# Local attention stack: token shift by DMA, mask in place in PSUM, weights in 128 KB parts, a new order

## The chip, the cores and the metric

One Trainium2 chip, all 8 cores, one program. The metric is the device time in microseconds of the slowest core. Core 2b and core 2b+1 share batch b: each works out all 1024 rows of the first stages and 640 rows (5 tiles of 128) of the last one.

## What is computed

Four sequences of 1024 tokens by 128 channels go through: layer norm and causal attention (16 heads of 64), an fp8-rounded projection, layer norm and full attention with rotary embedding (16 heads of 8), and then a stack of 6 layers, each of which is local attention followed by a feed-forward network. The change lies in that stack. Cut to what matters:

```python
def shift_tokens(t):                       # second half of the channels comes from the token before
    a, s = jnp.split(t, 2, -1)
    s = jnp.pad(s, ((0, 0), (1, 0), (0, 0)))[:, :-1]
    return jnp.concatenate([a, s], -1)
for l in range(6):
    q, k, v = split(shift_tokens(x) @ Wqkv[l])          # 128 -> 3 * 1024, 16 heads of 64
    q, k = rotary(l2norm(q) * q_scale), rotary(l2norm(k) * k_scale)
    sim = einsum(q, k) * 8                              # each window of 32 sees itself and the one before
    sim = where(mask, -max, sim); x = softmax(sim) @ v @ Wo[l] + x
    h = layernorm(shift_tokens(x)) @ W1[l] + b1         # 128 -> 2 * 341
    x = a * gelu(gate) @ W2[l] + b2 + x
```

All of it is float32.

## The kernel before, in words

`build` runs its phases one after the other: load, norm, causal attention, turn, norm, full attention, `local_phase` (the stack), output. The weights of the stack's first two layers come in during `full_attention_phase` (L949 to L952); those of layer l+1 during layer l.

**The stack's stream.** `local_phase` handles 6 layers x 5 tiles = 30 tiles in one stream, n = 5 l + t. The work of a tile is cut into pieces with names, and each engine has a list of them by hand: LO_TENSOR, LO_SCALAR, LO_VECTOR, LO_POOL (L1211 to L1225). `stream` walks a list once in every iteration c and runs piece (name, off) for tile n = c + off, so at any time some five tiles are under way, and tile n of one layer has to be finished before tile n+5, the same rows a layer later, can begin (L1517). Engines meet by semaphores alone; each works its list strictly in order. I call one pass of the list a step.

**The pieces of a tile, in the order of its data.** TensorE X (transpose of the tile, L1518), ScalarE XC (two half copies that do the first token shift, by writing the second half one column on, L1713 and L1714), TensorE Q0, K0, Q1, K1 (L1525), V0, V1 (L1530); ScalarE SQ (squares, L1718), VectorE ROT (rotary products, three instructions, L1638 to L1640) and SUM (sums of squares, L1644), GpSimd RA, CL, NW, U (rotary sum, norm, unit vectors), TensorE TQ, TK (transposes, L1535), ScalarE CTQ, CTK (copies); TensorE S0, S1 (scores, 64 small matmuls each, L1552) into PSUM banks 0 and 1; VectorE MS (adds the mask, PSUM to the SBUF tile diff, L1649), SM (row maximum L1656 and subtraction L1658, both in SBUF); ScalarE EX (exponential, L1739); TensorE T0, T1, ScalarE CT; VectorE DN (sum and reciprocal); TensorE Z0, Z1 (64 small matmuls each, L1572); VectorE NZ; TensorE TZ, ScalarE CZ; TensorE O (projection, L1587); VectorE MID (adds the residual into y_mid, L1678).

Then the feed-forward network. TensorE SH (L1595 to L1597) makes the shifted rows in PSUM by three products: identity times the first half, a matrix with ones beside its diagonal times the second half, and a matrix that brings the last row of the tile before. VectorE ST (statistics, L1681 and L1683), GpSimd RT (L1453, L1455), VectorE NO (normalizes from PSUM, L1687), TensorE F (transpose, L1600), ScalarE FC (L1758), TensorE HG and HA (L1607), ScalarE G (gelu, between two table loads, L1762 to L1765), VectorE PR (L1693), TensorE E (L1612), VectorE OUT (L1698) into y_in, from which X of tile n+5 reads.

**PSUM.** Banks 2 to 7 are shared: LO_BANK names each piece's bank, and `bank_free` makes a piece wait for whoever reads what the piece before it left in that bank. Banks 0 and 1 hold the scores alone; S0 waits for MS of the tile before (masked_done).

**DMA.** SyncE issues ten DMAs a tile that bring V into blocks of 64 keys (vblocks, L1400 to L1403), after V's copies and after Z of two tiles before. ScalarE issues the weights of layer l+1 when it does tile t = 1 of layer l: Wqk of 1024 KB and Wv of 512 KB behind SQ3 (L1275, L1276), Wo of 512 KB behind CZ1 (L1281), W1, W2 and b2 behind G (L1286 to L1289).

Of the kernel before, what the change touches and what calls it, by code (L numbers as in the profile page):

```python
# [873 lines left out]
def full_attention_phase(nc, keep):  # L874
# [12 lines left out]
    with ExitStack() as ctx:  # L887
# [49 lines left out]
        with nc.Block() as block:  # L937

            @block.sync
            def _(sp):  # L940
# [214 lines left out]
def build(nc, dram, out):  # L1155
    with ExitStack() as ctx:
# [28 lines left out]
        with ExitStack() as c1:  # L1185
# [19 lines left out]
CLEARS, CONSTANTS, WF_DMAS = 4, 4, 4  # L1205
# [9 lines left out]
LO_SCALAR = [("CV1", -1), ("XC", 0), ("EX", -2), ("SQ1", 0), ("CTQ0", -1), ("CZ1", -3), ("CT0", -2), ("SQ0", 0), ("SQ2", 0),
             ("CTK0", -1), ("SQ3", 0), ("CTK1", -1), ("CTQ1", -1), ("CZ0", -3), ("FC", -4), ("RN", 0), ("CT1", -2),
             ("G", -4), ("CV0", 0)]

LO_VECTOR = [("NO", -13), ("SUM1", -9), ("ROT0", -9), ("SUM2", -9), ("SUM0", -9), ("SUM3", -9), ("ROT2", -9), ("ROT3", -9),
             ("MS", -10), ("PR", -13), ("SM", -10), ("OUT", -13), ("MID", -12), ("NZ1", -11), ("NZ0", -11), ("ST", -12),  # L1220
             ("DN", -10), ("ROT1", -8)]
# [24 lines left out]
class LocalOperands:  # L1246


    def __init__(self, m, dram):
# [14 lines left out]
        self.shift = m.sb("lo_shift", [P, 2, P])  # L1264
# [7 lines left out]
    def load_projections(self, eng, l):  # L1272

        s = l % 2
        eng.dma_start(self.wqk[s][:], self.dram["Wqk"][l]).then_inc(self.wqk_loaded[s], 16)  # L1275
        eng.dma_start(self.wv[s][:], self.dram["Wv"][l]).then_inc(self.wv_loaded[s], 16)  # L1276

    def load_output(self, eng, l):

        s = l % 2  # L1280
        eng.dma_start(self.wo[s][:], self.dram["Wo"][l].rearrange("(k p) e -> p k e", p=P)).then_inc(self.wo_loaded[s], 16)  # L1281

    def load_feed_forward(self, eng, l):
# [14 lines left out]
def local_phase(nc, keep):  # L1298


    with ExitStack() as ctx:
# [4 lines left out]
        b1, ln, tables, mask, shift = lo.b1, lo.ln, lo.tables, lo.mask, lo.shift  # L1306
# [17 lines left out]
        row_max = m.sb("lo_row_max", [P, 2 * PAIRS])  # L1324
# [8 lines left out]
        stats = m.sb("ff_stats", [P, 2, 6])  # L1333
# [24 lines left out]
        vb_loaded = each("vb_loaded")  # L1358
# [7 lines left out]
        sh_mm, stats_done, mv_done, var_done, rstd_done, xn_done = (S(x) for x in ("sh_mm", "stats_done", "mv_done", "var_done", "rstd_done", "xn_done"))  # L1366
# [18 lines left out]
        with nc.Block() as block:  # L1385

            @block.sync
            def _(sp):
                sp.wait_ge(cleared, CLEARS)

                def load_blocks(l, t, n):


                    k = n % 2
                    for g in range(2):
                        sp.wait_ge(v_copied[g], n + 1)
                    at_least(sp, z_mm, n - 1)
                    for h in range(2):
                        o = LOC_HD * h
                        sp.dma_start(vblocks[k][o:o + WINDOW, 0], vrows[1 - k][P - WINDOW:P, h]).then_inc(vb_loaded[k], 16)  # L1400
                        sp.dma_start(vblocks[k][o + WINDOW:o + 2 * WINDOW, 0], vrows[k][0:WINDOW, h]).then_inc(vb_loaded[k], 16)
                        for b in range(1, BLOCKS):
                            sp.dma_start(vblocks[k][o:o + 2 * WINDOW, b], vrows[k][WINDOW * (b - 1):WINDOW * (b + 1), h]).then_inc(vb_loaded[k], 16)  # L1403
# [482 lines left out]
```

## Time and profile before

| what | value |
|---|---|
| median of 3 runs | 1129.3 us (1128.83 to 1142.61) |
| the profiled execution's own time | 1127.99 us |
| its span, slowest core (core 7) | 1126.2 us |
| spans of all cores | 1103.3 to 1126.2 us |
| TensorE busy, core 7 | 1027.3 us, 91% |
| VectorE, ScalarE, GpSimd busy | 797.7, 673.3, 441.9 us |

The span is from the first to the last instruction of one core; the device's own time is 1.8 us more. A row of a time line reads: start in us, duration in us, engine, line, operation, output <- inputs, shape, count, and in brackets how long the engine was idle just before and what ended that. "PEld" is the weight load of TensorE, which runs beside its matmuls. "issue" means that nothing in the profile was being waited for. A float32 matmul is two instructions, so counts are twice the calls in the code. "SPq" and "ACTq" are DMAs issued by SyncE and ScalarE.

### The profile page before, as it was taken

What the parts mean: (1) busy time and instruction counts of PE and PEld (TensorE: products, weight loads), DVE (VectorE), ACT (ScalarE), POOL (GpSimd) and SP (SyncE); (2) the same over time, 40 slices, a digit from 0 to 9 for tenths busy, and PEclk for the clock granted to TensorE, in tenths of its full rate; (3) what the DMA queues carried; (4) which work ended last, traced back from release to release, by engine and by line L of the source; (5) the groups of instructions that cost most, each with busy time, mean ns of one, the idle gap of its engine ahead of it and who ended that gap; (6) DMA issues with size and microseconds to landing.
All of it is one profiled execution on the core that took longest, in us unless ns stands there. A gap on an engine that the chain in (4) does not pass through costs nothing. (4 is left out here: it accounts for less than half of the span.)

```text
span 1126.2 us, 37834 instructions; the slowest of 8 cores (1103.3 to 1126.2 us)
## 1 busy us (share of the span) xinstructions
PE 1027.3 (91%) x15461; PEld 709.6 (63%) x15461; DVE 797.7 (71%) x1511; ACT 673.3 (60%) x1312; POOL 441.9 (39%) x621
## 2 busy tenths in 40 slices
PE   1899999999984899999789999989989999999995
PEld 0477677767763443333457677767767777777785
DVE  4355556555656558883599879878868898898962
ACT  1455555555541128877456757767757776767763
POOL 2000000000003212213488766758666767767640
PEclk9999999999997769999799999989989999999997
DMA  4000000000000700000121414331332242332210
GB/s 104 1 2 2 2 2 2 2 2 2 2 2 10 226 29 1 1 2 1 38 77 47 127 40 96 81 112 47 91 115 77 61 146 56 87 84 54 78 40 13
DMA packets 37671, 55.28 MB, mean 49 GB/s; under 512 B 6526, under 2 KB 19196, under 8 KB 36732
## 3 DMA queue, kind: packets, MB, share of 16 engines
q1 hardware_dynamic: 29588, 42.10, 14.2%
q10 hardware_dynamic: 7912, 10.75, 3.0%
q8 instruction: 125, 2.05, 0.8%
q14 instruction: 46, 0.38, 0.1%
HBM read 21.04 MB, written 0.33 MB: 19 GB/s over the span
## 5 line engine op out<-in xcount | busy, mean ns | idle before, releaser
L1417 POOL TENSOR_TENSOR lo_rot<-lo_by_cos,lo_by_sin 128x512 f32<-128x512 f32 x120 | 170.7, 1433 | 72.0 <-DVE lo_by_sin L1640 70.9
L1525 PE MATMUL lo_ps<-lo_wqk,lo_xT 128*128 128x512 f32 x240 | 128.8, 622 | 6.1 <-ACT lo_xT L1714 3.6
L1101 DVE TENSOR_REDUCE fa_row_max<-fa_ps 128x1 f32<-128x512 f32 x160 | 104.3, 687 | 34.8 <-PE fa_ps L1017 33.3
L743 POOL TENSOR_SCALAR n_var<-n_meanvar 128x4 f32<-128x4 f32 x2 | 0.5, 226 | 322.8 <-DVE n_meanvar L696 322.8
L518 DVE TENSOR_REDUCE ca_neg_max<-ca_ps 128x2 f32<-128x256 f32 (+3 forms) x64 | 86.9, 1357 | 54.6 <-PE ca_ps L466 54.6
L1440 POOL TENSOR_TENSOR lo_unit<-lo_rot,lo_rnorm 128x1024 f32<-128x1024 f32 x60 | 119.8, 1996 | 4.3
L572 ACT ACTIVATE ca_prob<-ca_ps,ca_neg_max 128x256 f32<-128x256 f32 (+7 forms) x128 | 93.9, 740 | 39.7 <-DVE ca_neg_max L518 39.7
L1136 ACT ACTIVATE fa_prob<-fa_ps 128x640 f32<-128x640 f32 x128 | 83.8, 712 | 22.3 <-PE fa_ps L1031 18.5
L1535 PEld LDWEIGHTS lo_ps<-ident,lo_unit 128*128 128x128 f32 x480 | 58.4, 142 | 49.3 <-issue 32.1
L475 PE MATMUL ca_ps<-ident,ca_prob 128*128 128x128 f32 x576 | 86.9, 278 | 1.8 <-ACT ca_prob L572 1.1
L1638 DVE TENSOR_TENSOR lo_by_cos<-lo_ps,lo_tables 128x512 f32<-128x512 f32 x120 | 80.5, 670 | 9.4 <-ACT lo_square L1718 9.4
L488 PE MATMUL ca_ps<-ca_val,ca_probT 128*64 128x64 f32 x2304 | 81.2, 225 | 1.4 <-ACT ca_colT L564 0.7
L463 PE MATMUL ca_ps<-ca_colT,ca_rowT 64*128 64x512 f32 (+3 forms) x384 | 79.3, 517 | 1.7 <-ACT ca_prob L572 1.7
L581 ACT COPY ca_probT<-ca_ps 128x512 f32<-128x512 f32 (+1 forms) x80 | 43.5, 543 | 62.1 <-PE ca_ps L475 56.6
L488 PEld LDWEIGHTS ca_ps<-ca_val,ca_probT 128*64 128x64 f32 x2304 | 72.4, 138 | 12.0 <-issue 6.6
L525 DVE COPY ca_probT<-ca_ps 128x512 f32<-128x512 f32 x80 | 50.6, 633 | 41.2 <-PE ca_ps L475 41.2
L1718 ACT ACTIVATE lo_square<-lo_ps 128x512 f32<-128x512 f32 x120 | 68.9, 601 | 16.1 <-PE lo_ps L1525 12.7
L1644 DVE TENSOR_REDUCE lo_sumsq<-lo_square 128x8 f32<-128x512 f32 x120 | 76.2, 678 | 0.0
L475 PEld LDWEIGHTS ca_ps<-ident,ca_prob 128*128 128x128 f32 x576 | 62.6, 141 | 14.0 <-issue 5.4
L1587 PEld LDWEIGHTS lo_ps<-lo_wo,lo_zT 128*128 128x128 f32 x480 | 60.8, 199 | 15.1 <-issue 14.7
L1535 PE MATMUL lo_ps<-ident,lo_unit 128*128 128x128 f32 x480 | 68.1, 275 | 1.9 <-DVE lo_by_sin L1640 1.2
L1552 PE MATMUL lo_ps<-lo_kT,lo_qT 64*32 64x64 f32 x3840 | 53.3, 225 | 12.2 <-issue 12.1
(185 smaller groups left out, 2256.8 us busy)
## 6 DMA issues: line engine op xcount, KB each, us to landing
lo_vblocks<-lo_vrows SPq DMA_DIRECT2D x180, 128.0 KB, 2.4
lo_vblocks<-lo_vrows SPq DMA_DIRECT2D x120, 64.0 KB, 2.1
lo_wqk<-in_Wqk ACTq DMA_DIRECT2D x4, 1024.0 KB, 5.1
lo_wqk<-in_Wqk SPq DMA_DIRECT2D x2, 1024.0 KB, 9.1
lo_wv<-in_Wv ACTq DMA_DIRECT2D x4, 512.0 KB, 7.0
lo_wo<-in_Wo ACTq DMA_DIRECT2D x4, 512.0 KB, 5.8
l_wqkv<-in_l_w SPq DMA_DIRECT2D x3, 512.0 KB, 13.2
lo_w<-in_W ACTq DMA_DIRECT2D x4, 341.0 KB
```

Source lines behind the costliest of these rows:

```text
L463: last = pe.matmul(sc[:, h, k:e], rowT[par][r, t * P:(t + 1) * P], colT[par][r, k:e], start=True, stop=(e < width_))
L475: last = pe.transpose(ps[:, T_BANK + g % 2, k * P:(k + 1) * P], prob[:, t % 2, h, j * P:(j + 1) * P], keep.ident[:])
L488: last = pe.matmul(bank[q, h * vd:(h + 1) * vd], probT[:, t % 2, 2 * j + h, q], val[par][:, j, h * vd:(h + 1) * vd], start=(j == 0 and h = ...
L518: dve.tensor_reduce(neg_max[:, t, :], sc[:, :, 0:(t + 1) * P], AX.X, ALU.max, negate=True).then_inc(max_done, 1)
L572: last = act.activation(prob[:, t % 2, h, 0:(t + 1) * P], sc[:, h, 0:(t + 1) * P], ACT.Exp, bias=neg_max[:, t, h:h + 1], accum_out=den[:, ...
L1101: dve.tensor_reduce(row_max[:, s, t, k, half:half + 1], shared(piece), AX.X, ALU.max).then_inc(reduced, 1)
L1136: act.activation(prob[:, j % 2, :, half * HALF_Q:(half + 1) * HALF_Q], ps[:, S_BANK + 2 * (u % 2):S_BANK + 2 * (u % 2) + 2, 0:HALF_Q], ACT ...
L1417: pool.tensor_tensor(rot[:, g].rearrange("p h d -> p (h d)"), by_cos[:, g], by_sin[:, g], ALU.add).then_inc(rot_done[g], 1)
L1440: pool.tensor_tensor(unit[:, a:b].rearrange("p c h d -> p (c h) d"), rot[:, a:b].rearrange("p c h d -> p (c h) d"), rnorm[:, s, 8 * a:8 * ...
L1525: pe.matmul(bank, tokens, wqk[ls][:, col:col + 512], start=True, stop=True).then_inc(qk_mm[c], 1)
L1535: last = pe.transpose(bank[:, j * P:(j + 1) * P], c[:, j * P:(j + 1) * P], keep.ident[:])
L1638: dve.tensor_tensor(oc, src, table(0, 0, LOC_HD), ALU.mult).then_inc(rot_parts[g], 1)
```

## The change

1. SH is gone, with its bank and the matrix `lo_shift`. In its place SyncE does SD behind MID: two DMAs from y_mid into a new SBUF tile `shifted` of [128, 64], of 127 rows by 256 bytes and of one row. ST takes two statistics (y_mid's first half, shifted) and joins them; NO is two instructions of 64 columns.
2. MS adds the mask in place, PSUM to PSUM; SM's maximum and subtraction read PSUM; S0 waits for SM of the tile before (diff_done) instead of MS.
3. The weights of a layer come in 20 parts of 128 KB or less, issued by SyncE, four a tile (W1, W2, W3, W0); ScalarE issues none. In full attention SyncE waits between the parts on the count of finished value products.
4. All lists are laid out anew, with one for SyncE, and banks given out anew.

```diff
-                for layer in range(2):
-                    lo.load_projections(sp, layer)
...
+                for k in range(2 * LOAD_PARTS):
+                    at_least(sp, pv_done, k)
+                    lo.load_part(sp, k // LOAD_PARTS, k % LOAD_PARTS)
...
+LO_TENSOR = [("T1", -3), ("K1", -1), ("F", -5), ("TZ0", -4), ("S0", -2), ("S1", -2), ("HG", -5), ("V0", -1), ("HA", -5),
+             ("O", -4), ("V1", -1), ("ZB", -3), ("E", -5), ("Z0", -3), ("Z1", -3), ("TQ0", -1), ("X", 0), ("TK0", -1),
+             ("T0", -2), ("K0", 0), ("Q0", 0), ("Q1", 0), ("TZ1", -3), ("TK1", -1), ("TQ1", -1)]
+LO_SCALAR = [("CZ1", -4), ("CTK1", -2), ("CTQ1", -2), ("SQ3", -1), ("CT1", -3), ("FC", -5), ("CZ0", -4), ("RN", -1),
+             ("G", -5), ("CV0", -1), ("CV1", -1), ("EX", -2), ("XC", 0), ("CTQ0", -1), ("CT0", -2), ("SQ1", 0), ("SQ0", 0),
+             ("CTK0", -1), ("SQ2", 0)]
+LO_VECTOR = [("ROT1", 0), ("NO", -4), ("ROT0", 0), ("SUM2", 0), ("SUM0", 0), ("SUM1", 0), ("SUM3", 0), ("ROT3", 0),
+             ("MS", -1), ("ROT2", 0), ("PR", -4), ("MID", -3), ("SM", -1), ("OUT", -4), ("NZ1", -2), ("ST", -3), ("NZ0", -2),
+             ("DN", -1)]
+LO_POOL = [("KP", -2), ("CL", -1), ("NW", -1), ("U0", -1), ("RA2", -1), ("RA3", -1), ("U1", -1), ("RT", -4), ("YB", -4),
+           ("RA1", 0), ("RA0", 0), ("TB", 0)]
+LO_SYNC = [("SD", -3), ("W1", -1), ("W2", -1), ("W3", -1), ("VB", 0), ("W0", 0)]
+LO_FIRST, LO_LAST = 0, STREAM - 1 + 5
+LO_BANK = {"F": 2, "HG": 2, "HA": 3, "V0": 4, "O": 7, "ZB": 6, "Z0": 2, "E": 3, "X": 3, "K0": 6, "TQ0": 5, "TZ1": 3, "Q0": 2,
+           "T0": 7, "Q1": 5, "TK0": 4, "K1": 3, "TK1": 7, "TQ1": 6, "V1": 5, "TZ0": 7, "T1": 4}
...
+    def load_part(self, eng, l, part):
+        s, kind, g = l % 2, part // 4, part % 4
+        if kind < 2:
+            cols, rows = slice(512 * g, 512 * (g + 1)), slice(HALF * kind, HALF * (kind + 1))
+            eng.dma_start(self.wqk[s][rows, cols], self.dram["Wqk"][l, rows, cols]).then_inc(self.wqk_loaded[s], 16)
...
+                    elif piece == "SD":
+                        sp.wait_ge(mid_done, n + 1)
+                        at_least(sp, xn_done, 2 * (n - 1))
+                        sp.dma_start(shifted[k][1:P], keep.y_mid[0:P - 1, 1 + t, HALF:]).then_inc(sh_loaded[k], 16)
+                        sp.dma_start(shifted[k][0:1], keep.y_mid[P - 1:P, t, HALF:]).then_inc(sh_loaded[k], 16)
+                    elif 0 < l < DEPTH - 1:
...
+                        lo.load_part(sp, l + 1, 4 * t + g)
...
-                        dve.tensor_tensor(diff[:].rearrange("p j h k -> p h j k"), scores,
+                        dve.tensor_tensor(scores, scores,
...
-                        dve.tensor_reduce(row_max[:], rows, AX.X, ALU.max).then_inc(max_done, 1)
+                        dve.tensor_reduce(row_max[:], scores, AX.X, ALU.max).then_inc(max_done, 1)
...
-                        dve.wait_ge(sh_mm, n + 1)
-                        dve.bn_stats(stats[:, s], bank_of("SH")[:, 0:P]).then_inc(stats_done, 1)
+                        dve.wait_ge(sh_loaded[s], 32 * (n // 2 + 1))
+                        dve.bn_stats(stats[:, s, 0], keep.y_mid[:, 1 + t, 0:HALF]).then_inc(stats_done, 1)
+                        dve.bn_stats(stats[:, s, 1], shifted[s][:]).then_inc(stats_done, 1)
```

## Rows read from the trace of the kernel before

**Rows 1.** The page's head.

```profile
span 1126.2 us, 37834 instructions; the slowest of 8 cores (1103.3 to 1126.2 us)
```

**Rows 2.** The transposes X of the 30 tiles, one line's instructions.

```profile
L1518 PE MATMUL lo_ps<-ident,y_in x30: 301/329/447, 542.2 to 1060.0; 128*128 128x128 f32 x30
```

**Rows 3.** Busy time of each engine in three steps of the stack.

```profile
core 7: us, PE busy (x) PEld busy (x) DVE busy (x) ACT busy (x) POOL busy (x), PEclk, DMA share, GB/s
634.10:656.30 22.20, 19.09 (x348) 14.30 (x344) 15.75 (x31) 13.08 (x25) 14.10 (x17) 0.92 0.39 121
...
767.90:785.40 17.50, 17.39 (x351) 13.25 (x342) 15.66 (x31) 13.10 (x25) 13.59 (x17) 1.00 0.24 63
821.80:846.10 24.30, 20.36 (x347) 15.15 (x342) 15.76 (x31) 13.08 (x25) 12.51 (x17) 0.86 0.37 111
```

**Rows 4.** Time line of TensorE in the plain step: X, SH, K0, next X.

```profile
767.93 0.33 PE L1518 MATMUL lo_ps<-ident,y_in 128*128 128x128 f32 x1
768.09 0.33 PE L1595 MATMUL lo_ps<-y_mid,ident 128*128 128x64 f32 x2
...
768.99 1.10 PE L1525 MATMUL lo_ps<-lo_wqk,lo_xT 128*128 128x512 f32 x2
...
785.44 0.33 PE L1518 MATMUL lo_ps<-ident,y_in 128*128 128x128 f32 x1
```

**Rows 5.** Time line of a step in which weights come in.

```profile
640.83 0.53 ACTq L1275 DMA_DIRECT2D lo_wqk<-in_Wqk  x1
...
648.48 0.85 PE L1552 MATMUL lo_ps<-lo_kT,lo_qT 64*32 64x64 f32 x35 [3.00 <-issue]
```

**Rows 6.** Time line of VectorE in the plain step, in part.

```profile
768.04 1.29 DVE L1672 TENSOR_TENSOR lo_zrows<-lo_ps,lo_rden 128x512 f32<-128x512 f32 x2 [0.30 <-PE lo_ps L1572]
769.24 0.29 DVE L1681 BATCH_NORM_STATS2 ff_stats<-lo_ps 128x6 f32<-128x128 f32 x1
...
772.58 0.40 DVE L1687 TENSOR_SCALAR ff_xn<-lo_ps,ff_meanvar,ff_rstd 128x128 f32<-128x128 f32 x1
...
779.60 1.23 DVE L1649 TENSOR_TENSOR lo_diff<-lo_ps,lo_mask 128x1024 f32<-128x1024 f32 x1 [0.46 <-PE lo_ps L1552]
...
781.52 1.20 DVE L1656 TENSOR_REDUCE lo_row_max<-lo_diff 128x16 f32<-128x1024 f32 x1
782.75 1.23 DVE L1658 TENSOR_TENSOR lo_diff<-lo_diff,lo_row_max 128x1024 f32<-128x1024 f32 x1
784.76 0.29 DVE L1698 TENSOR_TENSOR y_in<-lo_ps,ff_yb 128x128 f32<-128x128 f32 x1 [0.78 <-PE lo_ps L1612]
784.97 0.28 DVE L1678 TENSOR_TENSOR y_mid<-lo_ps,y_in 128x128 f32<-128x128 f32 x1
```

**Rows 7.** The page's DMA issues: KB each, us from issue to landing.

```profile
lo_vblocks<-lo_vrows SPq DMA_DIRECT2D x120, 64.0 KB, 2.1
lo_wo<-in_Wo ACTq DMA_DIRECT2D x4, 512.0 KB, 5.8
out<-xq SPq DMA_DIRECT2D x1, 320.0 KB, 2.5
```

**Rows 8.** DMA queue of ScalarE from 814 to 826 us.

```profile
q10 hardware_dynamic: 650, 0.59, 17.8%
```

**Rows 9.** DMA packets of 256 bytes, 346.9 to 347.6 us (cos, sin).

```profile
DMA packets 143, 0.03 MB, mean 46 GB/s; under 512 B 143, under 2 KB 143, under 8 KB 143
q1 hardware_dynamic: 143, 0.03, 20.8%
```

**Rows 10.** TensorE where Z0 and Z1 stand side by side.

```profile
579.46 0.69 PE L1572 MATMUL lo_ps<-lo_vblocks,lo_probT 64*32 64x64 f32 x44
581.18 1.07 PE L1572 MATMUL lo_ps<-lo_vblocks,lo_probT 64*32 64x64 f32 x84 [1.03 <-issue]
```

**Rows 11.** Time line of TensorE near the end.

```profile
1100.84 0.43 PE L1595 MATMUL lo_ps<-y_mid,ident 128*128 128x64 f32 x2
...
1111.55 0.41 PE L1595 MATMUL lo_ps<-y_mid,ident 128*128 128x64 f32 x2 [0.67 <-DVE y_mid L1678]
```

More of the change, by code:

```diff
@@ L1215 @@
[L1215 to L1221, printed above, removed]
@@ L1331, in local_phase @@
         zT = m.sb("lo_zT", [P, 2, QUAD * P])
-        stats = m.sb("ff_stats", [P, 2, 6])
+        stats = m.sb("ff_stats", [P, 2, 2, 6])
+        shifted = [m.sb(f"ff_shifted{k}", [P, HALF]) for k in range(2)]
         meanvar = m.sb("ff_meanvar", [P, 2, 2])
@@ L1389, in _, with do @@
                 sp.wait_ge(cleared, CLEARS)
-                def load_blocks(l, t, n):
+                def do(l, t, n, piece, g):
                     k = n % 2
[L1395 to L1403, printed above, removed]
@@ L1405, in _ @@
-                for n in range(STREAM):
-                    load_blocks(n // QT, n % QT, n)
+                    if piece == "VB":
+                        for h in range(2):
+                            sp.wait_ge(v_copied[h], n + 1)
+                        at_least(sp, z_mm, n - 1)
+                        for h in range(2):
+                            o = LOC_HD * h
+                            sp.dma_start(vblocks[k][o:o + WINDOW, 0], vrows[1 - k][P - WINDOW:P, h]).then_inc(vb_loaded[k], 16)
+                            sp.dma_start(vblocks[k][o + WINDOW:o + 2 * WINDOW, 0], vrows[k][0:WINDOW, h]).then_inc(vb_loaded[k], 16)
+                            for b in range(1, BLOCKS):
+                                sp.dma_start(vblocks[k][o:o + 2 * WINDOW, b], vrows[k][WINDOW * (b - 1):WINDOW * (b + 1), h]).then_inc(vb_loaded[k], 16)
+                    elif piece == "SD":
[4 more added lines that the diff above has]
+                    elif 0 < l < DEPTH - 1:
+                        if g == 0 and t < 2:
+                            for c in range(4):
+                                sp.wait_ge(qk_mm[c], QT * l)
+                        elif g == 0 and t == 2:
+                            for c in range(2):
+                                sp.wait_ge(v_mm[c], QT * l)
+                        elif g == 0 and t == 3:
+                            sp.wait_ge(o_mm, QT * l)
+                        elif g == 0:
+                            sp.wait_ge(e_mm, QT * l)
+                            sp.wait_ge(yb_done, QT * l)
+                        lo.load_part(sp, l + 1, 4 * t + g)
@@ L1536, in do @@
                         last.then_inc((tq_mm if piece[1] == "Q" else tk_mm)[g], 1)
-                    elif piece[0] == "S" and piece != "SH":
+                    elif piece[0] == "S":
                         if g == 0:
@@ L1588, in do @@
                         last.then_inc(o_mm, 1)
-                    elif piece == "SH":
-                        pe.wait_ge(mid_done, n + 1)
-                        if n == 0:
-                            pe.wait_ge(constants, 16 * CONSTANTS)
-                        now, before = keep.y_mid[:, 1 + t], keep.y_mid[:, t]
-                        pe.matmul(bank[:, 0:HALF], keep.ident[:], now[:, 0:HALF], start=True, stop=True)
-                        pe.matmul(bank[:, HALF:P], shift[:, 0], now[:, HALF:], start=True, stop=False)
-                        pe.matmul(bank[:, HALF:P], shift[:, 1], before[:, HALF:], start=False, stop=True).then_inc(sh_mm, 1)
                     elif piece == "F":
-                        pe.wait_ge(xn_done, n + 1)
+                        pe.wait_ge(xn_done, 2 * n + 2)
                         pe.transpose(bank[:, 0:P], xn[:], keep.ident[:]).then_inc(f_mm, 1)
@@ L1686, in do @@
                         at_least(dve, f_mm, n)
-                        dve.tensor_scalar(xn[:], bank_of("SH")[:, 0:P], meanvar[:, s, 0:1], rstd[:, s:s + 1], ALU.subtract, ALU.mult).then_inc(xn_done, 1)
+                        for c, rows in enumerate((keep.y_mid[:, 1 + t, 0:HALF], shifted[s][:])):
+                            dve.tensor_scalar(xn[:, HALF * c:HALF * (c + 1)], rows, meanvar[:, s, 0:1], rstd[:, s:s + 1], ALU.subtract, ALU.mult).then_inc(xn_done, 1)
                     elif piece == "PR":
```

91 lines of the change are left out of this document (33 added, 58 removed).

## Prediction

> **What bounds the kernel now.** I read the page's head first [rows 1], then where the stack lies: X of tile 0 starts at 542.2 and of tile 29 at 1060.0 [rows 2], so the stack is some 580 of 1126 us and everything ahead of it is touched by the change only in how weights are issued. Then the table by windows for single steps [rows 3]. In a plain step of 17.5 us TensorE is busy for 17.39, its clock is whole, VectorE is busy for 15.66, ScalarE 13.1, GpSimd 13.6: the plain step is TensorE's own work and nothing else. By the time line two X are 785.44 - 767.93 = 17.51 apart [rows 4]. The other steps in that table are 4.7 and 6.8 us longer, with 2 to 3 us less busy share and a clock of 0.92 and 0.86. From X of tile 6 at 634.1 (the window's start) to X of tile 29 there are 23 steps in 425.9 us; 23 x 17.51 is 402.7, so 23.2 us are lost in such steps, most of it in three of them, one for each of layers 1 to 3. The time line of the first shows where: ScalarE issues the 1024 KB of Wqk at 640.83, and 5 us later TensorE stands still for 3.00 us amid S1, between two matmuls of one group, waiting for nothing that a semaphore shows [rows 5]. I read this as TensorE's instructions arriving late, behind the weights, in the piece that uses up instructions fastest (64 matmuls and 64 weight loads in 0.8 us). The half clock after it, the rest of the 4.7, follows the standstill.
>
> **The change part by part.** I work against the profiled execution's 1127.99 us; the median is 1.3 us above.
>
> *SH goes.* From SH's first matmul to K0 it is 768.99 - 768.09 = 0.90 us of TensorE's line [rows 4]. A part of that is K0 waiting for ScalarE's two copies behind X; the new list puts TK0 and T0 (0.87 us) there, work that has to be done anyway. So TensorE's own step becomes 17.51 - 0.90 = 16.61 us, or down to 16.3 if S0 and S1, and Z0 and Z1, run a little faster side by side. I take 16.5.
>
> *VectorE's work* in a step, 15.66 [rows 3]. ST reads two halves: one more BN_STATS, from 0 (half the columns each) to 0.29. NO in two: one more instruction, 0 to 0.40 [rows 6]. I take +0.25 for both, as half the columns saves half the part that grows with them. SM's subtraction takes one wide operand in place of two from SBUF, the maximum reads PSUM: MS reads PSUM too, and with 1.23 it costs what they do [rows 6], so 0. MS writing PSUM is shown nowhere: from no change (1.23) to twice (2.46). I take no change, since VectorE reads PSUM at the price of SBUF. So 15.9 against 16.5: VectorE fits, with 0.6 to spare. That is the cover of every stall in VectorE's line from now on.
>
> *SD comes, and puts a DMA into a loop.* MID -> SD -> ST stands in VectorE's line, and ST waits with NZ0, DN, ROT1 and the next step behind it. Between MID and ST the list has SM 2.4, OUT 0.2 and NZ1 0.6 [rows 6], and everything else stands from ST to the next MID: 15.9 - 2.4 - 0.2 - 0.6 - 0.3 (MID) = 12.4 us. So the step can't be shorter than 12.4 + 0.3 + L, where L is from MID's end to ST's start. Price of L: the V block transfer of 64 KB, 32 rows of 2 KB, lands 2.1 us after issue [rows 7], which with 2 packets on each of 16 engines is nearly all fixed (about 1.9); the output transfer has 40 packets of 512 bytes on an engine, at 27 ns a packet some 1.1, and lands after 2.5, so its fixed part is only 1.3 to 1.4 [rows 7]. The data of SD depends on how many of the 16 DMA engines carry its 127 rows. Rows give a hint: the 650 packets of ScalarE's queue in the W1, W2, b2 load [rows 8] are 128 + 256 + 85 + 128 = 597 data packets (a row or 512 bytes each) and 53 others. A 128-row transfer has 16 of those others (one semaphore write an engine), so 53 = 16 + 16 + 5 + 16, and the transfer of 85 rows used 5 engines, the largest number up to 16 that divides 85. 127 has no divisor but 1: SD's large DMA would use one engine. A packet of 256 bytes takes 0.208 x 16 x 0.7 us / 143 = 16 ns [rows 9], so 127 of them 2.1 to 2.3 us on one. L is then 1.3 to 1.9 fixed + 2.2 + 0.2 for two semaphores, 3.7 to 4.3; I take 4.0. The ends: 2.2 if it is spread (2.0 + 0.2), and, at the rate of Wo (64 packets on an engine, landing 5.8, so (5.8 - 1.9) / 64 = 61 ns each [rows 7]), 1.9 + 7.7 + 0.2 = 9.8. The one I take is nearest to the packet's own size and free queue. At the head of the list SM, OUT and NZ1 cover 3.2 of the 4.0.
>
> The Trainium skill, "DMA: Bandwidth & Descriptors", section "Why a DMA increments its semaphore by 16 and not by 1", says that a transfer runs on the largest k up to 16 that divides the slowest dimension, and names 127 partitions as a case that gets 1. The 53 above agree with it; no row here shows 127. By a reader who takes the DMA to be spread, L would be 2.2 and the loop no bound at all.
>
> *The step* is the larger of 16.5 and 12.4 + 0.3 + 4.0 = 16.7, and two bounds so close don't mesh perfectly: I take 16.8. 23 x (17.51 - 16.8) = 16.3 us less.
>
> *Other waits of the new order*, laid along TensorE's 16.6 us: K0 0.9 behind X (ScalarE's copies take the same 0.9); T0 0.4 after EX at the earliest; F and TQ1, which take banks that ROT0 and ROT1 empty, 0.3 to 0.4 after these; all are covered, thinly. SyncE's queue: 2 for SD, 4 parts and 10 for V, each issue some 0.55 us, 9 of 16.8; V blocks are needed two steps later, so what is queued behind SD's wait loses nothing.
>
> *Weights in parts.* The three long steps lose what 1.5 MB at once cost. 384 KB at once (W1 to W3) is still a quarter of that, in 20 steps, near Z0 and Z1; but the step has 0.3 us of slack on TensorE. I keep 3 to 4 of the 23.2: 20 us less. ScalarE loses 28 issues, off the path. In full attention the parts come one for each product: DMA was hidden there, 0.
>
> *Ramp and tail.* In the first six steps SH is missing twice: -1. At the end only a few tiles are under way; successive SH are 10.7 apart and MID -> SH -> ST -> NO -> F is the chain [rows 11]. There L in place of SH's 0.9 shows: four steps of 0.5 to 1 and the last tile 3: +5.
>
> Sum: 1128.0 - 16.3 - 20 - 1 + 5 = 1095.7; with 1.3 to the median, 1097.
>
> **Rivals.**
> (a) *Spread.* SD lands in 2.1 as V's blocks do. The loop is 14.9, the step TensorE's 16.5, the tail +2: 1129.3 - 23.2 - 20 - 1 + 2 = 1087. For: no row shows 127 rows. Against: the 53.
> (b) *VectorE becomes the bound*: MS in place costs twice. The loop has it whole: 16.8 + 1.2 = 18.0, so 23 x 0.5 = +11, and longer steps hide the fetches: 1129.3 + 11 - 20 - 1 + 5 = 1124. Nearly the same: one fetch stall like the 1.03 where Z0 and Z1 stand side by side [rows 10] in each step, since the new list has S0, S1 and Z0, Z1 together; 0.7 of it beyond the slack gives 16.1 more, 1113. That place stalled in one of four early steps, so not in each. Both together are the case "about no change", 1122.
> (c) *Slower*: SD is slow on its one engine. At 61 ns a packet L is 9.8 and the step 12.7 + 9.8 = 22.5: 23 x 5 = +115, the tail +25, the 20 still saved: 1249. It decides at L: gains and losses are equal where 23 x (step - 17.51) = 16, a step of 18.2, L 5.5, 26 ns a packet; slower by 2% from L 6.5, 34 ns. For: 256-byte packets queued on one engine are nowhere in the trace, and V and weight parts share the ring. Against: packets of 256 and 512 bytes at 16 and 27 ns, engines idle at SD's time.
> (d) *The parts don't help*, fetches stall as often and shorter: 15 of the 20 come back, 1112. Inside the forecast's range.
>
> **Numbers.** A measurement tells about 2% of this kernel, 22.6 us, from no change. Forecast with (d) 0.58, from 1085 to 1115; (a) 0.12; (b) 0.18; (c) 0.12. Predicted 1097. Range 1080 to 1126: it holds (a), the forecast and (b); (c) and a little at either end are left out. Faster than 1106.7: 0.12 + 0.48 = 0.60; within 2%: 0.27 (0.10 of the forecast, most of (b)); slower 0.13.
>
> **What would show it.** Plain steps of 16.5 to 17.1 between X; VectorE's wait before ST under 1 us, and 3.6 to 4.4 from MID's end to ST; 128 data packets of SD at 16 to 20 ns; MS at 1.2; no standstill above 1.5 us in S1 and the clock whole from tile 7 on. It is wrong if ST waits 2 us or more, if MS passes 2 us, or if TensorE stands in Z or S in most steps.

## The result, and the profile after

The changed kernel takes 1156.0 us (median of 5 runs, 1150.4 to 1228.4) where the kernel before takes 1129.3: 1.024 times as long, 95% interval 1.0206 to 1.0281. It is slower by 2.4%; the forecast was 1097, 3% faster, and its range ended at 1126. Every kernel has executions in a slower state (here the one of 1228.4): ratios and intervals are of the others, medians in us and their differences of all. The profiled execution took 1158.9 us; its slowest core is core 3.

The page's head, to [rows 1], and then spans and granted clocks of TensorE for two of the cores:

```profile
span 1157.1 us, 37684 instructions; the slowest of 8 cores (1124.0 to 1157.1 us)
```

```profile
core 3: 1157.1 us, clock 0.928
core 7: 1124.0 us, clock 0.976
```

Where the time lies is seen by cutting the stack at X of tiles 0, 6 and 29. The median over the eight cores of each part, in us:

| kernel | tiles 0 to 6 | 23 steps, 6 to 29 | from X of tile 29 to the end |
|---|---|---|---|
| before | 91.0 | 425.0 | 65.1 |
| after | 99.9 | 435.9 | 72.0 |
| forecast, by the text | 90 | 389 | 70 |

So 10.9 us come in the steps, 8.9 in the ramp (tiles 0 to 6) and 6.9 in the tail (behind X of tile 29). Core 3 has 441.1 in the steps, core 7 423.8, the least. I read core 7 for the mechanisms, because its clock is whole there; the other cores stand at half clock for 3 to 21 us of the 23 steps.

**A plain step and the others.** Busy time by windows, core 7, for one plain step, a longer one and all 23, with the columns of [rows 3]:

```profile
core 7: us, PE busy (x) PEld busy (x) DVE busy (x) ACT busy (x) POOL busy (x), PEclk, DMA share, GB/s
741.50:758.00 16.50, 16.07 (x338) 12.18 (x337) 15.73 (x30) 12.42 (x25) 10.59 (x15) 1.00 0.35 91
785.50:805.20 19.70, 17.24 (x370) 13.07 (x374) 17.88 (x36) 14.35 (x29) 12.52 (x16) 1.00 0.38 100
...
628.40:1052.20 423.80, 380.19 (x7731) 281.88 (x7730) 385.78 (x760) 305.00 (x576) 281.83 (x361) 1.00 0.32 87
```

The first is as long as forecast, 16.5 us. VectorE's 15.7 in it is not its work for a tile, as the engines drift against each other: over the 23 steps it is 385.8 us, 16.8 a step, where 15.9 was forecast. And only six of the 23 steps of this core lie at 16.6 us; fourteen are 18.5 to 20.2 long. The clock stays at 1.00, so it isn't the clock that makes them longer. What TensorE waited for says more (TensorE's waits, core 7, from 600 to 1060 us; total, times, longest):

```profile
PE lo_ps L1611 <- DVE lo_by_sin L1651: 15.8, 26, 0.7
PE lo_ps L1572 <- issue: 9.9, 7, 2.0
PE lo_ps L1592 <- issue: 7.2, 7, 1.6
PE lo_ps L1545 <- DVE lo_zrows L1683: 4.9, 11, 1.0
```

Two things are new. F (L1611) waits in every step, for a rotary product (L1651): F takes bank 2, which ROT0 has to empty first, and ROT0 stands behind NO in VectorE's list. And S (L1572) and Z (L1592) stand with nothing that a semaphore shows, as S1 did in [rows 5] (three times in the 23 steps of that core), but now 14 times.

**A standstill in Z.** Time line of core 7, TensorE and SyncE:

```profile
663.27 0.65 SPq L1410 DMA_DIRECT2D ff_shifted<-y_mid  x1
663.96 0.88 SPq L1411 DMA_DIRECT2D ff_shifted<-y_mid  x1
664.12 1.36 PE L1592 MATMUL lo_ps<-lo_vblocks,lo_probT 64*32 64x64 f32 x114
664.88 2.31 SPq L1277 DMA_DIRECT2D lo_wqk<-in_Wqk  x3
667.07 0.34 PE L1592 MATMUL lo_ps<-lo_vblocks,lo_probT 64*32 64x64 f32 x14 [1.59 <-issue]
```

After 114 matmuls of a group of 128 TensorE stands for 1.59 us. The DMA view of 664.3 to 664.5 us has one packet, of the queue that loads instructions:

```profile
DMA packets 1, 0.02 MB, mean 82 GB/s; under 512 B 0, under 2 KB 0, under 8 KB 0
q8 instruction: 1, 0.02, 33.6%
```

33.6% of sixteen engines for 0.2 us is 1.08 us for this one packet, of 16 KB. It has landed at 665.6; TensorE stops at 665.5 and goes on at 667.07, 1.5 us behind the landing. That is the rule and not this case alone: the eight cores have 139 standstills over 1 us without a releaser in the stack, and 131 of them end 1.2 to 1.8 us (median 1.4) behind the landing of such a packet, of which one comes in some 7 us. In the kernel before it is all 32, with the same median; in [rows 5] the packet only begins 0.7 us after TensorE has stopped, which fits the forecast's reading that the weights held it up. So in these places TensorE waits for its instructions. My reading is that the two halves of Z, side by side, use them up faster than the packets bring them; the experiments have to show that.

**NO.** VectorE, GpSimd and TensorE's F in a step, core 7:

```profile
745.51 0.31 DVE L1702 TENSOR_SCALAR ff_xn<-y_mid,ff_meanvar,ff_rstd 128x64 f32<-128x64 f32 x1
745.73 1.28 DVE L1702 TENSOR_SCALAR ff_xn<-ff_shifted,ff_meanvar,ff_rstd 128x64 f32<-128x64 f32 x1
746.93 0.68 DVE L1649 TENSOR_TENSOR lo_by_cos<-lo_ps,lo_tables 128x512 f32<-128x512 f32 x1
...
747.86 0.41 DVE L1651 TENSOR_TENSOR lo_by_sin<-lo_ps,lo_tables 128x256 f32<-128x256 f32 x1
```

```profile
745.67 1.29 POOL L1439 TENSOR_TENSOR lo_rot<-lo_by_cos,lo_by_sin 128x512 f32<-128x512 f32 x1 [2.75 <-DVE lo_by_sin L1651]
```

```profile
748.32 0.33 PE L1611 MATMUL lo_ps<-ident,ff_xn 128*128 128x128 f32 x1 [0.43 <-DVE lo_by_sin L1651]
```

Two instructions of one kind and size, 0.31 and 1.28 us. The long one starts 0.06 us after GpSimd's RA1 and ends with it. The one instruction that read PSUM before was 0.40 [rows 6], and over 30 tiles NO is 43.7 us where it was 11.9: 1.1 us a tile more, four times what the forecast gave for NO and ST together. It is so in 26 of 30 tiles; near the end of the stack, with RA1 gone, the same instruction takes 0.30. ROT0 ends behind it at 748.27, and F starts.

The trace of the kernel before had such a hold. SM's subtraction, whose wide operands both lie in SBUF there, is 1.23 us in [rows 6]; in 11 of the 30 tiles it takes more than 1.4, and the longest started 0.07 us behind one of GpSimd's rotary additions and ended 1.08 us behind it (core 7, kernel before):

```profile
1004.50 2.28 DVE L1658 TENSOR_TENSOR lo_diff<-lo_diff,lo_row_max 128x1024 f32<-128x1024 f32 x1
```

**SD and the rest** stand nearly as forecast. VectorE's groups with shapes kept apart, core 7, 600 to 1060 us (busy and mean ns, then the idle time before them):

```profile
L1668 DVE TENSOR_TENSOR lo_diff<-lo_ps,lo_row_max 128x1024 f32<-128x1024 f32 x25 | 30.6, 1224 | 0.9
L1659 DVE TENSOR_TENSOR lo_ps<-lo_ps,lo_mask 128x1024 f32<-128x1024 f32 x25 | 30.6, 1223 | 3.0 <-PE lo_ps L1572 2.9
L1694 DVE BATCH_NORM_STATS2 ff_stats<-y_mid 128x6 f32<-128x64 f32 x25 | 5.6, 226 | 16.6 <-DMA ff_shifted<-y_mid 16.5
```

MS in place in PSUM costs 1.22, no more than into SBUF. From MID's end to ST's start the median is 4.05 to 4.15 us on every core (forecast 4.0). The DMA view of 665.70 to 666.41 us shows 50 of SD's 127 packets; they start one after the other, 14.1 ns apart:

```profile
DMA packets 50, 0.01 MB, mean 18 GB/s; under 512 B 50, under 2 KB 50, under 8 KB 50
q1 hardware_dynamic: 50, 0.01, 7.9%
```

All 127 take 1.8 us, in each of the 30 tiles of each core. The forecast had 16 ns and 2.1 to 2.3 us; so what is fixed in the 4.1 us, 2.3, is more than the 1.5 to 2.1 that it took, and the two errors nearly cancel. By the Trainium skill ("DMA: Bandwidth & Descriptors", section "Why a DMA increments its semaphore by 16 and not by 1") 127 rows go over one engine, and the trace agrees: the packets come one by one, and with 112 rows (run 4) they start within 0.3 us. But ST waits for SD 0.7 us a step (16.5 in 24 steps).

**The ramp.** TensorE's first tiles, core 7:

```profile
528.14 0.30 PE L1538 MATMUL lo_ps<-ident,y_in 128*128 128x128 f32 x1 [0.88 <-PEq L937]
529.99 5.40 PE L1545 MATMUL lo_ps<-lo_wqk,lo_xT 128*128 128x512 f32 x8 [1.55 <-ACT lo_xT L1729]
540.64 2.07 PE L1550 MATMUL lo_ps<-lo_wv,lo_xT 128*128 128x512 f32 x2 [4.39 <-DVE lo_by_sin L1651]
543.39 1.12 PE L1555 MATMUL lo_ps<-ident,lo_unit 128*128 128x128 f32 x4 [0.68 <-ACT lo_vrows L1764]
544.30 0.42 PE L1538 MATMUL lo_ps<-ident,y_in 128*128 128x128 f32 x1
```

V1 takes bank 5, which ROT2 must have emptied, and ROT2 is the last of VectorE's four; the new list has the next X behind V1 of the tile before. With no other tile under way TensorE stands 4.39 us in the first step, 3.19 in the second. The first X are 16.2 and 15.5 us apart; they were 11.4 and 13.0. These two make 7.3 us of this core's longer ramp.

**The tail.** VectorE at the last tile, core 7; in [rows 11] TensorE stood 0.67 us until MID was done and then made the shifted rows in 0.41, and now ST waits for SD:

```profile
1106.35 0.28 DVE L1691 TENSOR_TENSOR y_mid<-lo_ps,y_in 128x128 f32<-128x128 f32 x1
1110.57 0.23 DVE L1694 BATCH_NORM_STATS2 ff_stats<-y_mid 128x6 f32<-128x64 f32 x1 [2.75 <-DMA ff_shifted<-y_mid]
```

### The profile page after: what moved, and what is told of

Its sections match the earlier page's. It is cut to its first block and busy times, and to the rows that moved or that the text cites. A ratio compares the mean times of both kernels' runs of the same rounds, so it can differ in the third digit from the quotient of the medians.

```text
span 1157.1 us, 37684 instructions; the slowest of 8 cores (1124.0 to 1157.1 us)
## 1 busy us (share of the span) xinstructions
PE 1020.7 (88%) x15281; PEld 700.0 (60%) x15281; DVE 822.2 (71%) x1571; ACT 678.8 (59%) x1312; POOL 418.8 (36%) x621
## 5 line engine op out<-in xcount | busy, mean ns | idle before, releaser
L1439 POOL TENSOR_TENSOR lo_rot<-lo_by_cos,lo_by_sin 128x512 f32<-128x512 f32 x120 | 151.6, 1274 | 118.3 <-DVE lo_by_sin L1651 118.0
L1462 POOL TENSOR_TENSOR lo_unit<-lo_rot,lo_rnorm 128x1024 f32<-128x1024 f32 x60 | 114.1, 1902 | 8.9 <-issue 6.4
L1733 ACT ACTIVATE lo_square<-lo_ps 128x512 f32<-128x512 f32 x120 | 72.1, 601 | 46.3 <-PE lo_ps L1545 46.0
L1134 ACT ACTIVATE fa_prob<-fa_ps 128x640 f32<-128x640 f32 x128 | 83.8, 712 | 22.2 <-PE fa_ps L1029 18.5
L1550 PE MATMUL lo_ps<-lo_wv,lo_xT 128*128 128x512 f32 x120 | 69.6, 665 | 10.4 <-DVE lo_by_sin L1651 9.6
L1555 PE MATMUL lo_ps<-ident,lo_unit 128*128 128x128 f32 x480 | 73.1, 291 | 2.5 <-ACT lo_vrows L1764 1.4
L1655 DVE TENSOR_REDUCE lo_sumsq<-lo_square 128x8 f32<-128x512 f32 x120 | 73.5, 672 | 0.2 <-ACT lo_square L1733 0.2
L1545 PEld LDWEIGHTS lo_ps<-lo_wqk,lo_xT 128*128 128x128 f32 x240 | 43.6, 206 | 43.5 <-issue 23.4
L1618 PEld LDWEIGHTS lo_ps<-ff_xnT,lo_w 128*128 128x128 f32 x360 | 51.8, 207 | 22.5 <-issue 11.7
```

The source lines that it names most:

```text
L1134: act.activation(prob[:, j % 2, :, half * HALF_Q:(half + 1) * HALF_Q], ps[:, S_BANK + 2 * (u % 2):S_BANK + 2 * (u % 2) + 2, 0:HALF_Q], ACT ...
L1439: pool.tensor_tensor(rot[:, g].rearrange("p h d -> p (h d)"), by_cos[:, g], by_sin[:, g], ALU.add).then_inc(rot_done[g], 1)
L1462: pool.tensor_tensor(unit[:, a:b].rearrange("p c h d -> p (c h) d"), rot[:, a:b].rearrange("p c h d -> p (c h) d"), rnorm[:, s, 8 * a:8 * ...
L1545: pe.matmul(bank, tokens, wqk[ls][:, col:col + 512], start=True, stop=True).then_inc(qk_mm[c], 1)
L1655: dve.tensor_reduce(sumsq[:, s, 8 * g:8 * g + 8], square[:, g].rearrange("p (h d) -> p h d", d=LOC_HD), AX.X, ALU.add).then_inc(sumsq_done ...
```

## The experiments

Each ratio is against the kernel before on the same chip; for the changed kernel it was 1.0244. "Steps" are the 23 steps, as above, median over the cores. "Standstills" are those over 1 us that nothing releases, from X of tile 6 on.

**1. S and Z apart.** In TensorE's list of the changed kernel:

```diff
-("S0", -2), ("S1", -2), ("HG", -5),
+("S0", -2), ("HG", -5), ("S1", -2),
-("ZB", -3), ("E", -5), ("Z0", -3), ("Z1", -3),
+("ZB", -3), ("Z0", -3), ("E", -5), ("Z1", -3),
```

> The changed kernel with HG again between S0 and S1 and E again between Z0 and Z1, nothing else. Theory F (TensorE's instructions come late where 256 small ones stand side by side): the standstills of 1.2 to 2.5 us in S and Z, some 13 to 17 of them and 21 to 27 us a core, shrink to under 5 us in all; the time falls by 12 to 20 us, to 1136 to 1144. Theory G (they come late because SD, the V blocks and the weight parts are in the way of the fetch): as many standstills as before, time unchanged within 5 us.

1133.6 us, ratio 1.0084 (1.0055 to 1.0114): 22 us less (18 by the ratios), at the upper end of what was expected or above it. Standstills fall from 13 to 18 a core (20 to 31 us together) to 5 to 7 (6 to 9 us), not to under 5 us as expected. The steps are 15.6 us shorter by the median core (420.3). F still waits (TensorE's waits, core 7):

```profile
PE lo_ps L1611 <- DVE lo_by_sin L1651: 16.0, 24, 0.7
PE lo_ps L1572 <- issue: 6.7, 7, 1.3
```

**2. NO first.** In VectorE's list:

```diff
-LO_VECTOR = [("ROT1", 0), ("NO", -4), ("ROT0", 0),
+LO_VECTOR = [("NO", -4), ("ROT1", 0), ("ROT0", 0),
```

> The changed kernel with NO ahead of ROT1 in VectorE's list instead of behind it. Theory N (NO's second instruction, which reads and writes SBUF alone, is held until GpSimd's add RA1 ends): it falls from 1.27 to 0.31 us, VectorE's busy time in a step by 1 us, the steps without a standstill from 17.5 to 16.6; the time falls by 10 to 20 us, to 1136 to 1146. Rival (the 1.27 us is the instruction's own, for its two reads or the tile that a DMA wrote): it stays 1.27 us and the time stays.

1127.0 us, ratio 0.9994 (0.9964 to 1.0023): 29 us less, more than expected. F's wait goes, since ROT0 ends sooner. NO's instructions by form, core 3:

```profile
L1702 DVE TENSOR_SCALAR ff_xn<-ff_shifted,ff_meanvar,ff_rstd 128x64 f32<-128x64 f32 x24 | 7.4, 309 | 0.0
L1702 DVE TENSOR_SCALAR ff_xn<-y_mid,ff_meanvar,ff_rstd 128x64 f32<-128x64 f32 x24 | 5.5, 229 | 0.0
```

**3. NO's halves swapped.** Is it the tile that a DMA wrote, or the overlap?

```diff
-for c, rows in enumerate((keep.y_mid[:, 1 + t, 0:HALF], shifted[s][:])):
+for c, rows in ((1, shifted[s][:]), (0, keep.y_mid[:, 1 + t, 0:HALF])):
```

> The changed kernel with the two halves of NO the other way round: shifted first, y_mid second. Theory (an instruction of VectorE that runs beside GpSimd's rotary addition ends only with it, whichever half it is): now the instruction on y_mid lasts 1.27 us and the one on shifted 0.31, steps and time as in the changed kernel, 1150 to 1160 us. Rival (the tile shifted, which a DMA wrote, is what is slow to read): the first instruction on shifted lasts 1.27 us and the second 0.3.

A single run, 1147.9 us. The long one is now the instruction on y_mid (core 7), so it is the overlap:

```profile
L1702 DVE TENSOR_SCALAR ff_xn<-y_mid,ff_meanvar,ff_rstd 128x64 f32<-128x64 f32 x24 | 30.6, 1275 | 0.0
L1702 DVE TENSOR_SCALAR ff_xn<-ff_shifted,ff_meanvar,ff_rstd 128x64 f32<-128x64 f32 x24 | 7.4, 307 | 0.0
```

**4. SD spread over engines**, as 112, 15 and 1 rows:

```diff
-sp.dma_start(shifted[k][1:P], keep.y_mid[0:P - 1, 1 + t, HALF:]).then_inc(sh_loaded[k], 16)
+sp.dma_start(shifted[k][1:113], keep.y_mid[0:112, 1 + t, HALF:]).then_inc(sh_loaded[k], 16)
+sp.dma_start(shifted[k][113:P], keep.y_mid[112:P - 1, 1 + t, HALF:]).then_inc(sh_loaded[k], 16)
```

> The changed kernel with SD's 127 rows as 112 + 15, so three DMAs. Theory D (127 rows go over one DMA engine, and the loop MID, SD, ST sets the step): from MID's end to ST 3.0 to 3.3 us instead of 4.1, VectorE's waits before ST (16 to 21 us a core) fall under 5, the time falls by 8 to 18 us. Rival (SD's landing costs nothing while standstills and NO set the step): the wait goes, the time stays within 5 us. If the rows are spread anyway, 4.1 stays or grows by the third issue.

1155.3 us, ratio 1.0272 (1.0236 to 1.0308): no gain, a miss of the theory. The rival's time held, but not its condition: the wait for SD did not go. From MID's end to ST it is 4.1 to 4.6, no shorter, though the 112 packets now start within 0.2 to 0.3 us in place of 1.8. SyncE's and VectorE's time line, core 3:

```profile
715.69 0.54 SPq L1410 DMA_DIRECT2D ff_shifted<-y_mid  x1
716.27 0.87 SPq L1411 DMA_DIRECT2D ff_shifted<-y_mid  x1
717.19 0.56 SPq L1412 DMA_DIRECT2D ff_shifted<-y_mid  x1
```

```profile
715.37 0.29 DVE L1692 TENSOR_TENSOR y_mid<-lo_ps,y_in 128x128 f32<-128x128 f32 x1 [1.50 <-PE lo_ps L1608]
720.36 0.23 DVE L1695 BATCH_NORM_STATS2 ff_stats<-y_mid 128x6 f32<-128x64 f32 x1 [1.29 <-DMA ff_shifted<-y_mid]
```

The third issue starts 1.5 us behind MID's end, where the last one started 0.7 us behind it before (663.96 against 663.24), so what the spread data saves, SyncE's issues cost.

**5. The parts alone, on the old order.** The kernel before with 20 parts a layer through SyncE, paced as in the change; nothing else:

```diff
-                    if t == 1 and 0 < l < DEPTH - 1:
...
+                        lo.load_part(sp, l + 1, 4 * t + g)
```

> The kernel before with the weights in parts through SyncE alone (four parts ahead of each tile's V blocks), its order, SH and mask as they were. Theory W (1.5 MB at once delay the instruction fetch): the three standstills of 3 to 4 us and the half clock behind them go, the time falls by 12 to 18 us, to 1111 to 1117. Rival (parts only spread the same delay over more steps): 1125 to 1132, with more standstills under 2 us.

1112.4 us against 1128.4, 16 us less, as expected for this run (the forecast had 20); its few runs give no interval. The steps are 409.7, 15.3 less: a core stands at half clock for 15 us of the steps in the kernel before and for none here, and standstills fall from 3 to 5 a core to 0 to 4. This part of the change is a gain, and it was hidden in the result.

**6. The old order with the pieces side by side**, on kernel 5:

```diff
-("S0", 1), ("HG", -2), ("S1", 1), ("HA", -2)
+("S0", 1), ("S1", 1), ("HG", -2), ("HA", -2)
-("Z0", 0), ("E", -2), ("Z1", 0)
+("Z0", 0), ("Z1", 0), ("E", -2)
```

> The old order with weights in parts, in which only HG moves behind S1 and E behind Z1. Theory (side by side is enough for the standstills): in the old order TensorE has no slack, so 13 to 18 standstills of 1.2 to 2.5 us add in full: 1112 + 18 to 28 = 1130 to 1140 us. Rival (the standstills belong to the new list's DMAs, SD and its packets, not to the place of S and Z): 1109 to 1116 us, with 5 or fewer standstills.

1137.8 us, ratio 1.0089 (1.0051 to 1.0126): 25 us above kernel 5, as expected, steps 430.8. The standstills are there without SD, though fewer than the 13 to 18 expected: 7 to 12 a core, 10 to 16 us. TensorE's waits, core 7:

```profile
PE lo_ps L1538 <- DVE y_in L1718: 13.3, 23, 1.1
PE lo_ps L1592 <- issue: 5.7, 5, 1.7
```

The first row is the edit's own side effect: E stands later, so X waits for OUT. It takes what side by side is quicker, and the shortest steps stay at 17.5 to 17.6. Of the 21 us in the steps some 9 are idle time without a releaser, and up to 8 can be the half clock, which TensorE has for 15 us of the steps here (median core) and for none in kernel 5. The rest isn't told apart from X's wait.

**7. No weights in the stack**; layers 2 to 5 work with those of layers 0 and 1, so this kernel leaves a part of the work out.

```diff
-                        lo.load_part(sp, l + 1, 4 * t + g)
+                        pass
```

> The changed kernel, but layers 2 to 5 get no weights of their own: the 80 transfers of weights in the stack are left out, and those layers compute with the weights of layers 0 and 1. Theory (instructions run out side by side whatever else is loaded): 1150 to 1158 us and still 12 or more standstills on a core. Rival (the weight parts delay the loading of instructions): 1128 to 1140 us, 6 or fewer standstills.

1147.0 us, ratio 1.0167 (1.0084 to 1.0250), below the theory's range and above the rival's. Core 7 still has 18 standstills, 29.9 us, in an execution of 1173.6 us in which cores 2 and 3 of the other die were the long ones. The packets that bring instructions take no less either: 1.05 us in the median, 1.09 in the changed kernel. So the parts are not what makes instructions late; that they add a few us isn't excluded.

**8. Both repairs**, 1 and 2 together:

> The changed kernel with both repairs: HG between S0 and S1, E between Z0 and Z1, and NO at the head of VectorE's list. Theory (two separate causes): the standstills amid S1 and Z1 cost 22 us and the second NO instruction beside GpSimd's addition 29 us, and they add: 1156 - 22 - 29 = 1105 us, with 5 or fewer standstills, 0.31 us for the second NO and steps of 16.6 to 17.0 between X. Rival (one slack, counted twice: with either gone the other is hidden): no better than the better of the two alone, 1122 to 1127 us.

1123.7 us, ratio 0.9979 (0.9952 to 1.0006). My theory fell, the rival's number held: 22 and 29 are 32 together, and by the intervals this kernel isn't told apart from run 2. No standstill is left in the 23 steps and NO's second half takes 0.31, yet the steps are 409.2, 17.7 us in the median. With SD split as well, and then with V0 in place of HG between S0 and S1:

> Both repairs and SD in three DMAs (112, 15 and 1 rows). From the split alone: the third issue on SyncE costs what the spread data saves, so within 4 us of the kernel with both repairs, 1103 to 1110 us. Rival (with the other two causes gone the loop MID, SD, ST is the bound, and it gets shorter): 3 to 8 us below the kernel with both repairs.

> The kernel with all three repairs, and V0 in HG's place between S0 and S1, HG behind S1. TensorE waits 6.6 us in 430 at HG for ScalarE's copy of the rows that F turned. Theory (thin waits of the new list, 0.6 us a step, are a part of what keeps the step at 17.6): this one goes and the time falls by 4 to 8 us, to 1113 to 1118 us. Rival: HG's chain (GELU, PR, E) is late in its place and E waits instead: 1119 to 1128 us.

1121.4 us (0.9957, 0.9931 to 0.9982) and 1122.4 (0.9974, 0.9945 to 1.0002). The split alone stays within 4 us of both repairs, as expected, though not in the range that was worked out from 1105. In the latter my theory missed and the rival's number held, by another way than it said: the wait at HG is gone, and waits of TensorE for VectorE at the line of Q0 and K0 took its place (4.7 us in 9, core 5).

What keeps the step at 17.7? VectorE's waits with both repairs, core 5, 600 to 1030 us:

```profile
DVE lo_ps L1659 <- PE lo_ps L1572: 14.3, 24, 1.2
DVE ff_stats L1694 <- DMA ff_shifted<-y_mid: 11.4, 24, 0.9
DVE lo_zrows L1683 <- PE lo_ps L1592: 10.7, 24, 0.6
DVE y_mid L1691 <- PE lo_ps L1607: 6.3, 25, 0.5
```

VectorE waits for SD in every step, 0.48 us, and for TensorE at MS (0.59) and MID (0.26). The two last stand in the loop too, between ST and the next MID; the wait at NZ lies between MID and ST, beside SD.

**9. The loop opened.** On the kernel with both repairs; the shift before the feed-forward network is left out:

```diff
-                        dve.wait_ge(sh_loaded[s], 32 * (n // 2 + 1))
+                        dve.wait_ge(mid_done, n + 1)
+                        at_least(dve, sh_loaded[1 - s], 32 * ((n - 1) // 2 + 1))
-                        dve.bn_stats(stats[:, s, 1], shifted[s][:]).then_inc(stats_done, 1)
+                        dve.bn_stats(stats[:, s, 1], keep.y_mid[:, 1 + t, HALF:]).then_inc(stats_done, 1)
```

> The kernel with both repairs, but ST and NO take the second half of the channels straight from y_mid: the token shift before the feed-forward network is left out of the computation. SD's DMAs still run, nobody waits for them beyond the tile before. Theory (with both repairs in, the loop MID, SD, ST is what keeps the step at 17.6 us): steps of 16.7 to 17.1, the tail 5 us shorter, 1096 to 1106 us. Rival (TensorE's own 17 us and the waits between it and VectorE keep it there, the wait for SD lies beside them): steps of 17.4 or more, only the tail shorter, 1113 to 1120 us.

1105.3 us, ratio 0.9815 (0.9781 to 0.9849): the theory, at its upper end. Steps 396.7 (17.1 in the median), tail 64.7. From MID's end to ST it is 3.6 us where it was 4.1, and the step is shorter by as much. Busy time by windows and TensorE's longest wait, core 5:

```profile
600.00:1020.00 420.00, 409.59 (x8210) 304.72 (x8189) 384.98 (x804) 324.08 (x611) 295.86 (x384) 1.00 0.33 91
```

```profile
PE lo_ps L1618 <- ACT ff_xnT L1774: 6.8, 25, 0.3
```

TensorE is busy for 97.5%: it is the bound again. So the wait for SD costs 12.5 us in the steps and 6 in the tail.

**10. For a better kernel**, on kernel 5: HA too between S0 and S1; the mask in place; both.

```diff
-("S0", 1), ("HG", -2), ("S1", 1), ("HA", -2)
+("S0", 1), ("HG", -2), ("HA", -2), ("S1", 1)
```

> The old order with weights in parts, and HA as well as HG between S0 and S1. Theory (what counts is the time between the pieces that use up instructions fastest): the last of the standstills amid S1, 6.4 us in 440 on the slowest core, go: 1104 to 1110 us. Rival (one piece between is enough, what is left comes of the weight parts): 1110 to 1115 us, with as many standstills.

> The old order with weights in parts, and of the change's other edits only the mask added in place in PSUM (S0 waits for SM of the tile before). Theory: MS stays at 1.23 us, SM's subtraction falls to 1.23, nothing of it is on the path since TensorE bounds this order: within 3 us of the old order with parts, 1109 to 1115 us. Rival: S0's later release (SM ends 2.4 us after MS) reaches TensorE: 1120 us or more, with S0 waiting for VectorE.

> The best of what the runs gave, for its own sake: the old order with weights in parts, HG and HA between S0 and S1, and the mask added in place. Theory: nothing of the mask is on the path, so as without it, 1107 to 1111 us. Rival: the later release of S0 costs: 1113 us or more.

1110.1 us (ratio 0.9880, 0.9807 to 0.9954), 1111.4 (0.9865, 0.9749 to 0.9982) and 1105.5 (0.9818, 0.9777 to 0.9859). Six of the eight cores of the first have no standstill at all, but its time lies at the border of theory and rival, and 2 us less than kernel 5 isn't told apart. The second came as the theory had it. Both together are 1.5 us below what I expected; that the mask adds to it isn't told apart, as the intervals overlap. The last is the best version here: 1.8% under the kernel before, with SH in its place, and some 4% under the changed one.

## Why the prediction was wrong

**What held.** The parts (−16 for −20). SH's removal: TensorE's shortest steps are 16.6. MS at 1.2. SD's packets one by one, at 14.1 ns (forecast 16 to 20), and 4.1 us between MID and ST, though its two terms were off by 0.3 and more each, in opposite ways. The tail, +7 for +5.

**Where the miss lies.** The steps are 436 for 389, the ramp 100 for 90, the tail 72 for 70. Of the 47 us in the steps, 20 are still there with both repairs (409.2), which is step 3 below; the other 27 are steps 1 and 2.

**Step 1 that failed: side by side as a gain, and its stall "not in each" step.** The forecast took 0.1 us a step, at most 0.3, as a gain from S0, S1 and Z0, Z1 side by side, and put the stall of [rows 10] into rival (b) at 0.7 us a step. Side by side is quicker: from the first matmul of a pair to the next piece it is 1.41 us, apart twice 0.79 in run 8, and each piece behind such a border takes some 0.1 more. But each core has 13 to 18 standstills of 1.1 to 2.5 us, and the half clock behind some of them. The row was there: 1.03 us, in the one place of the early steps where the old list has Z0 and Z1 side by side. The reading, "in one of four early steps, so not in each", took it for chance; in the changed kernel core 7 has 14 such in 24 steps, and with them the sign that the forecast itself named for being wrong, TensorE standing in Z or S in most steps. Runs 1 and 6 show it from both sides.

**Step 2: the price of "NO in two: one more instruction, 0 to 0.40".** The forecast bounded it by rows of VectorE alone. What changed was the place of its operands: from PSUM to SBUF, in a part of the step where GpSimd works on SBUF. The step's own bound on it should have been a GpSimd instruction's length, 1.27 (runs 2 and 3). VectorE's work for a tile became 16.8 us in place of 15.9, its cover of 0.6 us went, and F waited in each step for ROT0, which stands behind NO. The trace of before had the hold: SM's subtraction took 1.44 us on average there, and 1.22 since it reads PSUM, a gain of 0.2 that the forecast put at 0. The Trainium skill has the rule on a page that the forecast did not use, "SBUF — State Buffer", section "Who interferes with whom": an instruction of VectorE in a two-port mode contends with GpSimd for the pair of ports that they share, whoever issues first has it for the whole instruction, and the other blocks; `tensor_scalar` is named among those that can enter such a mode. The trace agrees: 0.31 for the half that starts before RA1, 1.28 for the one that starts 0.06 us after it.

**Step 3: "two bounds so close don't mesh perfectly: I take 16.8".** The loop was summed as VectorE's work plus L, as if VectorE waited nowhere but at ST. With both repairs it also waits 0.59 us at MS and 0.26 at MID for TensorE: 12.4 + 0.3 + 0.85 + 4.1 = 17.65, and 17.7 is measured. The loop goes through TensorE as well; the term of 0.1 was 0.9. Run 9 shows it, and that it was the third limit, behind the other two: that is why 22 and 29 don't add.

**Step 4: the ramp, "−1".** It is +8.9. The forecast counted SH's instructions, and not that X now stands behind V1 and V1 behind ROT2. The rows of the ramp show it; it has no experiment of its own.

Rival (b) was the right kind, VectorE the bound and stalls in S and Z, but for a wrong instruction, MS in place of NO, so its 1122 missed as well. That number is not its own sum either: 1124 with the 16 of the stalls is 1140. A small slip of reading changes no term: the two long steps of [rows 3] have 3.0 and 3.8 us less busy time of TensorE, not 2 to 3. The chance of 0.13 for slower was given to SD alone, the part that came as forecast.

## What to carry to other kernels

Before a list is laid out anew, count TensorE's instructions per us: where 128 small matmuls with as many weight loads stand together, have something long between them, and take a single standstill of this kind in the trace as a rate, not as chance. When an operand moves from PSUM to SBUF, look at what GpSimd does at that time; a place three instructions earlier saved 29 us. And price a DMA in a loop with every wait that the loop's engine already has for its partners, and change one thing at a time: the parts' 16 us were hidden by the rest.

## What the runs showed of the hardware that was not expected

TensorE had a third granted clock. In the changed kernel cores 2 to 5 stay at 0.81 for some 150 us; core 3, by windows:

```profile
741.50:758.00 16.50, 16.45 (x324) 12.39 (x322) 14.98 (x30) 11.70 (x22) 11.84 (x15) 0.81 0.31 80
```

The kernel before, runs 1, 5 and 9 have no such stretch in their profiled execution; runs 2, 4 and 7 have it for 128 us or more on at least four cores, the others for 50 us at most or not at all. In run 2 the cores with a long stretch at 0.81 take 511.6 to 518.6 us from X of tile 0 to X of tile 29, the four without one 501.6 to 509.2; in the changed kernel it is 531.3 to 540.5 against 524.1 to 537.5. So cores with it are 4 to 10 us longer in the mean, which can be a part of what the changed kernel lost on its slowest core, and of what run 1 gained. That the clock is the cause, and what brings it, stays open: no run was made for it.
